# In a mixture of experts, ScalarE scales ten experts instead of eight and GpSimd adds up ten products

### Which function is being tuned?

```python
def _L0_ffn_ref(tokens, router_w, router_b, expert_w):
    ...
    logits = jnp.einsum('bsh,eh->bse', tokens, router_w) + router_b
    probs = jax.nn.softmax(logits, axis=-1)
    top_p, top_i = jax.lax.top_k(probs, TOP_K)                    # TOP_K = 6 of 16 experts
    top_p = top_p / (jnp.sum(top_p, axis=-1, keepdims=True) + EPS)
    ...
    gate = gate.at[jnp.arange(T)[:, None], flat_i].add(flat_p)
    acc = jnp.maximum(jnp.sum(gate, axis=-1), EPS)
    out = jnp.zeros_like(x)
    for e in range(E):
        out = out + x @ expert_w[e] * gate[:, e:e + 1]
    out = (out / acc[:, None]).reshape(B, S, H)
    out = out + EPS * jnp.sum(top_p, axis=-1, keepdims=True)
    return out
x = x + _L0_attn_ref(_layernorm(x, axis=-1), ...)
x = x + _L0_xattn_ref(_layernorm(x, axis=-1), ctx_1024, ...)
x = x + _L0_ffn_ref(_layernorm(x, axis=-1), L0_ffn_router_w, L0_ffn_router_b, L0_ffn_expert_w)
```

### Which lines change?

ScalarE scales ten experts, 8 to 15 as before and then 6 and 7, and VectorE scales six, 0 to 5. Experts 4 to 7 are in bank 1, which both engines now read: ScalarE's last two wait until VectorE has read its last expert of the tile (`acc`). GpSimd adds the ten products in four instructions, of 640, 256, 128 and 128 columns, where it had three, of 512, 256 and 128. The partial sums lie in the buffer `QKT`, which is free by then. The gates of the next step are spread five to a tile, and not six.

```diff
--- before.py
+++ after.py
@@ -1024,10 +1024,10 @@
 
 
         en = ["lm", "ld", "ex", "sm", "rc", "pr", "t8", "t8s", "mr", "sl", "gs", "s6", "s6e", "r6", "g1",
-              "ga", "gm", "gr", "gate", "gp", "tb", "y", "acc", "sc", "p1", "p2", "p3", "ab", "out"]
+              "ga", "gm", "gr", "gate", "gp", "tb", "y", "acc", "sc", "p1", "p2", "p4", "p3", "ab", "out"]
         e = {n: Signal(sem(f"moe_{n}")) for n in en}
         e_st = [sem("moe_stored0"), sem("moe_stored1")]
-        NA = 8
+        NA = 10
         ND = E - NA
         lm = sb("lm", [128, QW])
         le = sb("le", [128, QW, E])
@@ -1042,10 +1042,11 @@
         epsT = sb("epsT", [128, 2, QW])
 
         flat = P0[:].rearrange("p a j g q -> p (a j g q)")
-        n0, n1, n2 = 2 * QW * 128, 2 * NA * D, 2 * 4 * D
+        n0, n1, n2 = 2 * QW * 128, 2 * NA * D, NA * D
         tb = flat[:, 0:n0].rearrange("p (a b t) -> p a b t", a=2, b=QW)
         sc = flat[:, n0:n0 + n1].rearrange("p (a x d) -> p a x d", a=2, x=NA)
-        padd = flat[:, n0 + n1:n0 + n1 + n2].rearrange("p (a x d) -> p a x d", a=2, x=4)
+        padd = QKT[:].rearrange("r a b t g k -> r (a b t g k)").bitcast(F32)[:, 0:n2].rearrange(
+            "p (a x d) -> p a x d", a=2, x=NA // 2)
         acc = oT.rearrange("t a (x d) -> t a x d", d=D)[:, :, 0:2]
         psum3 = sb("psum3", [128, 2, D])
         ob = O
@@ -1154,9 +1155,12 @@
                     n = QW * s + b
                     act.wait_ge(e["p1"].sem, e["p1"].at(n - 1))
                     for x in range(NA):
-                        ex = E - NA + x
-                        if x % 4 == 0:
+
+                        ex = 8 + x if x < 8 else x - 2
+                        if x in (0, 4):
                             act.wait_ge(e["y"].sem, e["y"].at(4 * n + (1 if x == 0 else 3)))
+                        elif x == 8:
+                            act.wait_ge(e["acc"].sem, e["acc"].at(n + 1))
                         ins = act.activation(sc[:, b % 2, x, :],
                                              bank(b % 2, ex // 4)[:, ex % 4 * D:(ex % 4 + 1) * D],
                                              ACT.Copy, scale=gate[:, p, b, ex:ex + 1])
@@ -1173,13 +1177,15 @@
                     n, b2 = QW * s + b, b % 2
                     po.wait_ge(e["sc"].sem, e["sc"].at(n + 1))
                     po.wait_ge(e["p3"].sem, e["p3"].at(n - 1))
-                    po.tensor_tensor(padd[:, b2], sc[:, b2, 0:4], sc[:, b2, 4:8], ALU.add).then_inc(e["p1"].sem, 1)
+                    po.tensor_tensor(padd[:, b2], sc[:, b2, 0:5], sc[:, b2, 5:10], ALU.add).then_inc(e["p1"].sem, 1)
                     po.wait_ge(e["p1"].sem, e["p1"].at(n + 1))
                     po.tensor_tensor(padd[:, b2, 0:2], padd[:, b2, 0:2], padd[:, b2, 2:4], ALU.add
                                      ).then_inc(e["p2"].sem, 1)
                     po.wait_ge(e["p2"].sem, e["p2"].at(n + 1))
                     po.wait_ge(e["out"].sem, e["out"].at(n - 1))
-                    po.tensor_tensor(psum3[:, b2], padd[:, b2, 0], padd[:, b2, 1], ALU.add).then_inc(e["p3"].sem, 1)
+                    po.tensor_tensor(padd[:, b2, 0], padd[:, b2, 0], padd[:, b2, 1], ALU.add).then_inc(e["p4"].sem, 1)
+                    po.wait_ge(e["p4"].sem, e["p4"].at(n + 1))
+                    po.tensor_tensor(psum3[:, b2], padd[:, b2, 0], padd[:, b2, 4], ALU.add).then_inc(e["p3"].sem, 1)
 
         def moe_output(v, s, p, b):
 
@@ -1219,8 +1225,8 @@
                         ins = v.scalar_tensor_tensor(total, src, gate[:, p, b, x:x + 1],
                                                      X[:, n, :] if x == 0 else total, ALU.mult, ALU.add)
                     ins.then_inc((e["gp"] if x < ND - 1 else e["acc"]).sem, 1)
-                    if runs(1) and 1 <= x <= 6 and 6 * b + x - 1 < NGATE:
-                        gate_stage(v, 6 * b + x - 1, s + 1, 1 - p)
+                    if runs(1) and 1 <= x <= 5 and 5 * b + x - 1 < NGATE:
+                        gate_stage(v, 5 * b + x - 1, s + 1, 1 - p)
                     if x == 4 and b > 0:
                         moe_output(v, s, p, b - 1)
                     elif x == 4 and not (isinstance(s, int) and s == 0):
```

### Where does the old version spend its time?

One profiled execution on the slowest core, in us unless ns is written; L12 is line 12 of the kernel. 1 busy time (PEld: TensorE's weight loads), 2 busy tenths in 40 slices (PEclk: granted clock), 3 DMA queues, 4 the chain that ended last, 5 costly groups with the idle time before them and its releaser, 6 DMA issues.

```text
span 1598.3 us, 55781 instructions
## 1 busy us (share of the span) xinstructions
PE 1331.4 (83%) x19400; PEld 882.8 (55%) x19400; DVE 1321.9 (83%) x3898; ACT 1047.5 (66%) x2164; POOL 607.5 (38%) x1028
## 2 busy tenths in 40 slices
PE   4888888888858778877888878888689996898988
PEld 2555555555536666666677767677545553333333
DVE  5999999999748788777988878788557777999999
ACT  3777777777647667666888878788545443555565
POOL 0111111111023565554544434344533333666666
PEclk9999999999859899898999999999989997999999
DMA  7000000000000000000000000000000000000000
GB/s 182 23 0 0 0 0 0 0 0 0 1 1 3 4 3 3 3 3 3 6 15 15 11 14 14 11 14 10 2 0 1 0 0 6 17 17 16 16 16 20
DMA packets 25644, 18.05 MB, mean 11 GB/s; under 512 B 3888, under 2 KB 22816, under 8 KB 25504
## 3 DMA queue, kind: packets, MB, share of 16 engines
q1 hardware_dynamic: 25504, 16.00, 3.8%
HBM read 11.80 MB, written 4.19 MB: 10 GB/s over the span
## 4 chain that ended last, share of the span: by engine, by line
PE 40%; DVE 22%; issue 19%; ACT 15%; DVEq 1%; POOL 1%; ACTq 1%; SPq 0%; DMA 0%; POOLq 0%
DVE negm L681 5%; DVE V L1219 5%; PE B L246 4%; PE B L224 4%; PE SS L918 4%; PE B L940 4%; PE B L540 3%; PE SS L206 3%; ACT Y L325 2%; DVE QK L737 2%; PE SS L475 2%; PE B L236 2%; PE SS L207 2%; DVE V L1189 2%; PE B L543 1%
## 5 line engine op out<-in xcount | busy, mean ns | idle before, releaser
L681 DVE TENSOR_REDUCE negm<-SS 128x8 bf16<-128x1024 f32 (+1 forms) x256 | 304.2, 1188 | 47.5 <-PE SS L475 42.6
L335 DVE SCALAR_TENSOR_TENSOR Y<-Y,causal 128x512 f32<-128x512 f32 x256 | 170.0, 685 | 0.7 <-ACT Y L280 0.7
L483 PE MATMUL SS<-mT,sel 32*128 32x128 bf16 (+1 forms) x2048 | 154.5, 227 | 1.0 <-ACT T L608 0.9
L487 PE MATMUL SS<-QKT 32*128 32x128 f16 (+1 forms) x2048 | 149.0, 220 | 4.0 <-issue 4.0
L417 POOL TENSOR_SCALAR veps<-mv 128x1 f32<-128x1 f32 x64 | 14.3, 223 | 359.9 <-DVE mv L347 359.9
L280 ACT ACTIVATE Y<-SS 128x1024 f32<-128x1024 f32 x128 | 130.6, 1021 | 8.2 <-PE SS L207 6.0
L1143 PE MATMUL SS<-w_e,P 128*128 128x512 f32 x256 | 119.6, 611 | 14.1 <-DVE V L1219 12.9
L811 POOL TENSOR_TENSOR r<-r,mvc 128x256 f32<-128x256 f32 x64 | 39.3, 614 | 234.2 <-DVE mvc L763 234.2
L1143 PE MATMUL B<-w_e,P 128*128 128x512 f32 x256 | 118.3, 605 | 11.0 <-DVE V L1219 11.0
L475 PE MATMUL SS<-QKT 32*128 32x128 f16 (+1 forms) x2048 | 103.7, 220 | 25.5 <-DVE negm L681 11.2
L487 PEld LDWEIGHTS SS<-QKT 32*128 32x128 f16 (+1 forms) x2048 | 112.7, 113 | 5.3 <-issue 5.3
(11 more groups left out here) (214 smaller groups left out, 4047.2 us busy)
## 6 DMA issues: line engine op xcount, KB each, us to landing
out_dram<-O SPq DMA_DIRECT2D x64, 64.0 KB, 1.5
cx<-in_ctx SPq DMA_DIRECT2D x32, 120.0 KB, 2.2
mask_rows<-in_mask_Bx1xS2x_bk SPq DMA_DIRECT2D x1, 960.0 KB, 12.2
w_f<-in_L_xattn_ffW SPq DMA_DIRECT2D x2, 256.0 KB, 3.4
X<-in_x SPq DMA_DIRECT2D x1, 256.0 KB, 2.8
gb<-in_L_xattn_g SPq DMA_DIRECT2D x3, 64.0 KB, 4.9
gb<-in_L_xattn_b SPq DMA_DIRECT2D x3, 64.0 KB, 6.0
id<-in_c_ident SPq DMA_DIRECT2D x1, 64.0 KB, 2.3
```

The costliest lines, as they stand in the source:

```text
L335: v.scalar_tensor_tensor(mP[:, p, j], mP[:, p, j], P_LO, causal[:].unsqueeze(1).broadcast_to([128, NG, 128]), ALU.max, ALU.min).then_inc(m ...
L483: pe.matmul(SS[0:nkt, 2 + j % 2, h, :], sel[r, NG * bt + h, 0:nkt], mT[r, :], start=True, stop=False)
L487: mm = pe.matmul(SS[0:nkt, 2 + j % 2, h, :], QKT[r, p, bt, 1, h, 0:nkt], QKT[r, p, bt, 0, h, :], start=False, stop=True)
L681: v.tensor_reduce(negm[:, 2 * u:2 * u + 2, NG * b:NG * b + NG], SS[:, 0:2, :, 0:nk], AX, ALU.max, negate=True).then_inc(pa["max"].sem, 1)
```

### What were the times without the change?

| | before |
|---|---|
| time, median of 3 runs | 1597.61 us (1597.25 to 1600.19) |
| the profiled execution's own time | 1600.21 us |
| its span | 1598.3 us |
| TensorE busy, share of the span | 1331.4 us, 83% |
| VectorE busy | 1321.9 us, 83% |
| ScalarE busy | 1047.5 us, 66% |
| GpSimd busy | 607.5 us, 38% |

### What happened to the run time?

Change in run time: +4.1%.

| | before | after |
|---|---|---|
| time, median | 1597.66 us (1597.25 to 1600.19, 4 runs) | 1664.34 us (1663.03 to 1666.0, 4 runs) |
| ratio, 95% interval | | 1.0414 [1.0396, 1.0432] |
| span of the profiled execution | 1598.3 us | 1663.7 us |
| one tile of the mixture of experts | 3.95 us | 5.00 us |

The time rose by 66.7 us. The last line of the table is worked out from the output stores, one to a tile: the first and the 64th start at 1347.7 and 1596.3 us before, at 1346.6 and 1661.6 us after, and each difference is divided by 63. The first store comes at nearly the same moment, so the stages ahead of the mixture did not change; 64 times 1.05 us is 67 us, the whole loss.

What follows compares the result with a forecast made beforehand. The prediction took VectorE to bound the mixture before, and a ring of waits after: 5.2 us a tile against 4.0, 1.1 to 1.2 more, about 72 us over 64 tiles. Forecast 1670 us, between 1648 and 1695.

Steps and rivals of the forecast that it cites:

- The ring: In the mixture: final sum, expert 5, ScalarE's last two, GpSimd's sum follow in turn, 5.2 us a tile against 4.0.
- The size: A lap in the mixture takes 5.2 us against 4.0, some 1.1 to 1.2 us more, about 72 us over 64 tiles.
- What VectorE saves is lost in its wait: In the mixture, two scaled experts of about 0.33 us each leave VectorE, but its wait swallows the gain.
- The way to the other side: In the mixture, if GpSimd doesn't hold up the final sum, TensorE's 3.6 us a tile bounds: about 1574 us; faster 0.04.
- The clock: In the mixture, with TensorE busy about 70%, a lower granted clock could add more time; no size given.

### Why the prediction held, and where it missed

The prediction was 1670 us, slower, by a ring that the change closes; measured were 1664.34 us, against 1597.66 before. The direction and the mechanism held: a tile of the mixture took 5.00 us, where it had taken 3.95, because each tile must wait for the one before it to go round that ring. What the prediction said of VectorE's saving, and of the time without the ring, did not hold.

- **The ring.** The prediction said that VectorE's final sum of one tile, its expert 5 of the next (which stands behind that sum in VectorE's order), ScalarE's last two activations (which wait for expert 5) and GpSimd's sum must follow one another before the next final sum can start. That is the main cause, and it was shown at three links. With ScalarE's last two reading a bank that VectorE does not read, the kernel took 1665.09 us with the wait for expert 5 kept, and 1605.06 us without it: 60 us for one wait, at equal work. With the final sum moved behind expert 5 in VectorE's order, and nothing else, it took 1611.45 us. With one addition more on GpSimd, 0.57 us a tile, it took 1699.42 us, 35 more, although GpSimd had room.
- **The size.** The prediction made a lap 5.2 us; it is 5.00 on average, from 4.78 to 5.39. The term at fault is the final sum, put in at 0.51 us, its mean before. In a lap of 4.89 us that was followed through the trace, expert 5 starts 0.21 us after the final sum does: that sum runs when GpSimd has just finished, so no addition holds it, and the next instruction starts before it ends. The other terms came out close: two activations with the hand-off to GpSimd, from 1472.14 to 1472.85, 0.71 us (0.64 and a hand-off of 0.07 forecast), GpSimd's additions 1.54, 0.74, 0.45 and 0.47 us (1.54, 0.74, 0.49 and 0.49 forecast). Only the hand-off from GpSimd to the final sum is longer, 0.18 us for a forecast 0.07.
- **What VectorE saves is lost in its wait.** The prediction took two experts of about 0.33 us each off VectorE and had the wait swallow that. The wait is there: the final sum waits 76.5 us in 60 tiles, where it waited 4.9 in 59. The saving hardly is. VectorE is busy 132.00 us from 1360 to 1540, against 173.88 before, but in fewer tiles: 3.67 us a tile (132.00/180 of 5.00) against 3.81 (173.88/180 of 3.95), some 0.15 less. Part of what the experts freed went into instructions of the gates that are held while GpSimd adds 640 columns: one of them took 1045 ns on average, where it had taken 189 before.
- **The way to the other side.** The prediction said that, if the final sum is not held up by GpSimd, TensorE would bound the stage and the time fall to about 1574 us. This step failed: opening the ring does not bring it. With the wait for expert 5 taken away the time was 1605.06 us, no faster than before, since VectorE's busy time a tile is 3.81 us, just what it was before (173.88/180 of 3.95), with two experts fewer. The experts' share went into instructions held while GpSimd adds. Only when three of GpSimd's four additions were cut to 8 of every 128 columns as well did TensorE bind, at 3.39 us a tile and 1561.92 us in all. To read the saving off VectorE's busy share was the mistake: that share has held time in it, and more work on GpSimd makes more.
- **The clock.** The prediction kept a lower granted clock open, with TensorE busy 70%. TensorE was busy 43.59 of 60 us, 73%, from 1400 to 1460 us, and the clock was 1.00 in each stretch of 60 us from 1340 to 1640 us; it played no part.

What stays open: how much of the 6 us between the kernel with the final sum moved (1611.45 us) and the one without the wait (1605.06 us) is the late return of the banks to TensorE. From 1360 to 1560 us 35% of the first one's chain of waits lies on TensorE's products, and no more than 1% of the second one's, so some part of it seems to lie there.

### What carries over to other kernels?

When work moves from one engine to another, write down what each engine's last result of a tile waits for and follow it round: if the path comes back to the same instruction one tile later, its length bounds the tile, whatever room the engines have. Such a ring is cheaply opened by the order of instructions: a sum that waits for another engine belongs behind the instruction that this engine waits for. And an engine's busy time is not its work: look whether an instruction has the length it has alone.

### What did the runs show of the hardware?

VectorE's instruction on two SBUF operands, 128x128 float32 (the final sum), takes 0.29 us alone and, in the kernel without ScalarE's wait for expert 5, up to 1.55 us while GpSimd adds: there one that started at 1462.18 us, under an addition that ran from 1461.94 to 1463.47, ended at 1463.62. A `tensor_scalar` of 128x64 elements in SBUF (the gates' selection, L1098 in the changed kernel) took 1045 ns on average in the changed kernel from 1360 to 1540 us, ending 0.04 to 0.06 us after GpSimd's addition of 640 columns each time, and 186 ns with GpSimd's additions cut to 8 of every 128 columns. Scaled experts, which read one operand from PSUM and at most one tile from SBUF, stayed at 331 to 351 ns on average in the kernels before and after, without the wait, with the final sum moved, and with the additions cut. The Trainium skill, "SBUF — State Buffer", section "Who interferes with whom", states this as a lock: a VectorE instruction with two SBUF inputs, or in a mode that uses both ports, and a GpSimd instruction that reads SBUF exclude each other for the whole instruction. The lengths just given agree with it; which mode the `tensor_scalar` ran in no row shows.
